# Moving the layer-norm apply and the v eviction to ScalarE, and the v bias behind the weighted sum

### What does this kernel compute?

```python
q = (x @ q_w + q_b)                       # 16 heads of width 8
k, v = split(x @ kv_w + kv_b)
att = softmax(causal(q @ k.T / sqrt(8) + alibi))
y = att @ v                               # per head, then heads joined
x1 = layernorm(x + y @ o_w + o_b)         # (z - mean) / sqrt(var + 1e-5)
# 8 routed experts (top 2 by softmax(x1 @ gate_w.T)) and a shared one,
# each silu(x1 @ gate.T) * (x1 @ up.T) @ down.T, width 352
out = layernorm(x1 + shared(x1) + routed(x1))
```

### Which lines change?

The v eviction (a sum with a broadcast bias in four pieces on VectorE) becomes one copy on ScalarE; the bias is added, one value per partition, when ScalarE evicts the transposed normalised sum. The layer norm is applied by ScalarE as `rstd * z + shift`, out of `z` straight into the kept array, with `shift = -mean * rstd` made by two more small operations of POOL. POOL's copy of the result is gone, and TensorE transposes out of the kept array.

```diff
-        vb = sb("vb", [P, C])
+        vb = sb("vb", [P, 1])
...
-                        pe.wait_ge(S["ln_done"], st.at(-1, 12, 12))
-                        transposes([x1_tiles[:, i, :] for i in range(QT)], "x1T_ps")
+                        pe.wait_ge(S["x1_done"], st.at(-1, 4, 4))
+                        transposes([keep["x1"][:, (st.number - 1) * QT + i, :] for i in range(QT)], "x1T_ps")
...
 # ScalarE
+                    elif name == "v":
+                        act.wait_ge(S["v_ps"], st.at(1, 1, 1))
+                        if st.every or st.number + 1 >= 2:
+                            act.wait_ge(S["pv_ready"], st.at(-1, 4, 4))
+                        copy(vaug[st.par(1)][:, :, :, 0:HD], misc[:].rearrange("p (i h d) -> p i h d", i=QT, d=HD), "v_ready")
                     elif name == "yn":
                         act.wait_ge(S["ynT_ps"], st.at(-1, 1, 1))
-                        copy(ynT[:], misc[:], "ynT_ready")
+                        act.activation(ynT[:], misc[:], ACT.Identity, bias=vb[:, 0:1]).then_inc(S["ynT_ready"], 1)
+                    elif name == "ln":
+                        act.wait_ge(S["rstd_ready"], st.at(-1, 2, 2))
+                        act.wait_ge(S["shift_ready"], st.at(-1, 2, 2))
+                        for i in range(QT):
+                            act.activation(keep["x1"][:, (st.number - 1) * QT + i, :], z[:, i, :], ACT.Identity,
+                                           bias=shift[:, i:i + 1], scale=rstd[:, i:i + 1]).then_inc(S["x1_done"], 1)
...
 # GpSimd, after rstd
-                            elif item == "x1t" and st.has(-1):
-                                pool.wait_ge(S["ln_done"], st.at(-1, 12, 12))
-                                pool.tensor_copy(keep["x1"][:, bass.ds((st.number - 1) * QT, QT), :],
-                                                 x1_tiles[:]).then_inc(S["x1_kept"], 1)
+                                pool.tensor_tensor(minus_mean[:].unsqueeze(2), mean_var[:, :, 0:1], minus_one[:].unsqueeze(2),
+                                                   ALU.mult).then_inc(S["shift_ready"], 1)
+                                pool.wait_ge(S["rstd_ready"], st.at(-1, 2, 2))
+                                pool.wait_ge(S["shift_ready"], st.at(-1, 2, 1))
+                                pool.tensor_tensor(shift[:], minus_mean[:], rstd[:], ALU.mult).then_inc(S["shift_ready"], 1)
...
 # VectorE
-                    elif name == "v":
...
-                        for i in range(QT):
-                            ins = dve.tensor_tensor(
-                                vaug[st.par(1)][:, i, :, 0:HD],
-                                misc[:, i * P:(i + 1) * P].rearrange("p (h d) -> p h d", d=HD),
-                                vb[:].rearrange("p (h d) -> p h d", d=HD), ALU.add)
-                        ins.then_inc(S["v_ready"], 1)
...
-                    elif name == "ln":
-                        dve.wait_ge(S["rstd_ready"], st.at(-1, 2, 2))
-                        for i in range(QT):
-                            dve.tensor_scalar(x1_tiles[:, i, :], x1_tiles[:, i, :], mean_var[:, i, 0:1], rstd[:, i:i + 1],
-                                              ALU.subtract, ALU.mult).then_inc(S["ln_done"], 1)
```

### What does the profiler show before the change?

One profiled execution on the slowest core, in us unless ns is written; L12 is line 12 of the kernel. 1 busy time (PEld: TensorE's weight loads), 2 busy tenths in 40 slices (PEclk: granted clock), 3 DMA queues, 4 the chain that ended last, 5 costly groups with the idle time before them and its releaser, 6 DMA issues. The chain is left out here.

```text
span 1520.0 us, 30289 instructions
## 1 busy us (share of the span) xinstructions
PE 1208.2 (79%) x9443; PEld 855.8 (56%) x9444; DVE 855.9 (56%) x2155; ACT 770.0 (51%) x1659; POOL 605.3 (40%) x1064
## 2 busy tenths in 40 slices
PE   3799999999999999999853101189899989999776
PEld 1445555455555455555323000078799979999665
DVE  3878877778877778877334000035433325554566
ACT  1266666666666666666721000046566646666332
POOL 0144444434444434443424777500000025552677
PEclk9799999999999999999976555589899989999998
DMA  6643443343443343442105111100122223332232
GB/s 164 139 110 83 108 113 77 93 110 85 98 115 85 89 103 88 96 108 56 32 17 156 54 54 54 40 23 20 39 59 58 58 59 98 105 103 80 66 81 77
DMA packets 144008, 123.63 MB, mean 81 GB/s; under 512 B 21625, under 2 KB 130361, under 8 KB 143674
## 3 DMA queue, kind: packets, MB, share of 16 engines
q1 hardware_dynamic: 128350, 99.14, 26.0%
q0 software_dynamic: 8192, 16.79, 3.9%
q10 hardware_dynamic: 7356, 6.29, 1.7%
HBM read 73.14 MB, written 44.04 MB: 77 GB/s over the span
## 5 line engine op out<-in xcount | busy, mean ns | idle before, releaser
L528 ACT ACTIVATE probs<-scores 128x512 f32<-128x512 f32 x640 | 363.6, 594 | 180.6 <-PE scores L444 180.4
L566 POOL TENSOR_SCALAR_AFFINE_SELECT probs<-probs 128x256 f32<-128x256 f32 (+1 forms) x640 | 237.6, 378 | 371.1 <-ACT probs L528 365.9
L426 PE MATMUL maxed<-kstack,qstack 96*128 96x512 bf16 (+3 forms) x1024 | 272.6, 308 | 24.1 <-DMA kstack<-k_parts 20.7
L992 DVE TENSOR_TENSOR e_hid<-e_gate,e_up_ps 128x352 f32<-128x352 f32 x208 | 108.3, 521 | 277.8 <-ACT e_gate L1250 177.3
L444 PE MATMUL scores<-qstack,kstack 128*128 128x512 bf16 (+3 forms) x1024 | 237.5, 300 | 22.7 <-ACT probs L528 17.0
L1173 PE MATMUL e_gate_ps<-e_w_in,e_xT 128*128 (+1 forms) x624 | 163.0, 371 | 94.6 <-issue 57.9
L700 DVE TENSOR_REDUCE maxA<-maxed 128x4 f32<-128x512 f32 x256 | 175.4, 685 | 71.6 <-PE maxed L428 71.1
L1250 ACT ACTIVATE e_gate<-e_gate_ps 128x352 f32<-128x352 f32 x208 | 96.6, 464 | 196.5 <-remote 96.6
L428 PE MATMUL maxed<-causal,identb 128*128 128x128 bf16 x1024 | 196.0, 223 | 0.0
L460 PE MATMUL pv<-probs,vaug 128*32 128x512 f32 (+3 forms) x2048 | 190.3, 445 | 0.0
L426 PEld LDWEIGHTS maxed<-kstack,qstack 96*128 96x128 bf16 x1024 | 101.0, 99 | 149.5 <-issue 59.4
(11 more groups left out here) (160 smaller groups left out, 1751.9 us busy)
## 6 DMA issues: line engine op xcount, KB each, us to landing
qstack<-q_parts SPq DMA_DIRECT2D x64, 288.0 KB
kstack<-k_parts SPq DMA_DIRECT2D x192, 96.0 KB
x_sorted<-zeros SPq DMA_DIRECT2D x32, 288.0 KB, 4.4
e_xs<-x_sorted SPq DMA_DIRECT2D x144, 64.0 KB
y_sorted<-e_raw_down SPq DMA_DIRECT2D x144, 64.0 KB, 1.5
q_parts<-parts SPq DMA_DIRECT2D x16, 384.0 KB
k_parts<-parts SPq DMA_DIRECT2D x48, 128.0 KB
xin<-in_x SPq DMA_DIRECT2D x16, 256.0 KB, 5.1
```

The source lines that it names most:

```text
L426: pe.matmul(bank[:, col:col + (i + 1) * P], q[0:MAX_ROW, h, i * P:(i + 1) * P], ks[0:MAX_ROW, h, 0:(i + 1) * P], start=True, stop=False)
L528: act.activation(probs[g % 2][:, u * T:(u + 1) * T], scores[(UNITS * g + u) % SB][:], ACT.Exp).then_inc(S["exp_done"], 1)
L566: pool.affine_select(out=view, in_=view, compare_op=ALU.is_ge, fill=0.0, base=0, pattern=pattern, channel_multiplier=-1).then_inc(S["maske ...
L992: dve.tensor_tensor(hid[k][:, 0:F], gate[k][:], up_ps[k][:, 0:F], ALU.mult).then_inc(S["hid_done"], 1)
```

### How fast was the old version?

| what | value |
|---|---|
| time, median of 3 runs | 1524.8 us (1522.11 to 1529.29) |
| profiled execution | 1522.05 us, its span 1520.0 us |
| mean granted clock of TensorE | 0.912 of full speed |
| busy over the span: PE / DVE / ACT / POOL | 1208.2 / 855.9 / 770.0 / 605.3 us |
| exponentials, ACT, 128x512 (L528) | 640 of them, 594 ns each |
| a bank of maxima, DVE, 128x512 (L700) | 680 to 685 ns each |
| a 128x128 eviction, ACT (L1253, in the expert stage) | 277 ns each |

### What was expected?

TensorE was taken to bound the attention stage. A 5 us gain at the transposes, less 2.5 for later exponentials, plus 1.5 for maxima and POOL's copy, gave about 4 us less: 1521 us, 8 times in 10 between 1509 and 1532.

### Did it help?

| | before | after |
|---|---|---|
| time, median of 17 runs | 1525.18 us (1522.08 to 1532.86) | 1534.06 us (1530.96 to 1536.53) |
| span of the profiled execution | 1520.0 us | 1529.2 us |
| busy, PE / DVE / ACT / POOL | 1208.2 / 855.9 / 770.0 / 605.3 us | 1210.6 / 821.6 / 802.4 / 602.1 us |
| TensorE still before the transposes of the normed rows, 16 sequences | 23.0 us | 31.3 us |

What follows compares the result with a forecast made beforehand.

Steps and rivals of the forecast that it cites:

- POOL's two operations for the shift: Between the reciprocal root and ScalarE's norm: two operations like its 0.20 us one, about 0.5 us with the waits between.
- TensorE sets the pace: Attention stage, 60 to 760 us: TensorE busy 654.6 of 700 us; only effects on its 45 us of idle time count.
- the one wait to look at: TensorE before transposing the normalised rows: 1.14 us per sequence, about 18 us in all; predicted about 0.3 us shorter each.
- the forecast's sum: From reciprocal root to transposes: 1.6 us after the change against 1.93 before, gaining about 5 us in all.
- ScalarE's four 128x128 pieces of the norm: Norm on ScalarE before the transposes: estimated 1.0 us when following closely, from 0.277 us for one alone.
- the hand-over to TensorE: From the end of ScalarE's norm to the start of the transposes: 0.1 us.
- The exponentials that ScalarE starts later: Exponentials behind the norm start some 1.5 us later; TensorE waits 0.1 to 0.2 us more, 2 to 3 us in all.
- The rival: Delayed exponentials cost TensorE 1.0 us per sequence, nothing gained at the transpose: 16 us more, 1541 us; slower by over 0.5%: 0.17.
- A gain of 1 to 2 us from VectorE's earlier maxima and the end of POOL's copy: Attention stage: VectorE's earlier maxima and POOL no longer copying the result give perhaps 1 to 2 us more.
- the v copy finds room on ScalarE: The moved v copy fits where ScalarE idles while v is computed; no cost was put on it.

### Why was the prediction wrong?

The main cause of the measured outcome: TensorE, which is 93% busy in the attention stage and sets its pace, stands still before the transposes of the first norm's result, and the change lengthened this wait from 23.0 to 31.3 us over the 16 sequences, while the kernel became 8.2 us slower. The wait is longer because the way from the end of POOL's reciprocal root to the transposes grew from 1.93 to 2.41 us per sequence. Three runs show that it is the cause. With ScalarE doing the same work, but the transposes waiting for a second norm done by VectorE, the ratio to the kernel before fell from 1.0054 to 1.0011. With POOL's two operations for the shift left out, so that ScalarE used the plain mean as its bias, it fell to 0.9986. With ScalarE's four pieces replaced by one plain copy, which leaves out the norm's arithmetic, it fell to 0.9944.

Point by point:

- That TensorE sets the pace, so that work taken from VectorE brings nothing by itself, held. VectorE lost 34 us of busy time, and the kernel in which only the v eviction was moved, which takes 0.89 us per sequence off VectorE, ran at 1.0000 times the time before.
- That the one wait to look at is that of the transposes, held. (It was put at 18 us in all from sequences in the middle; it was 23.0, as the last sequence alone waits 4.8 us.) That it would become 0.3 us shorter per sequence did not: it became 0.45 us longer. The step that failed is a term in the forecast's sum for the way from the reciprocal root to the transposes: ScalarE's four 128x128 pieces of the norm, put at 1.0 us. It measured 1.65 us. The estimate came from a plain 128x128 eviction of 277 ns elsewhere in the profile, but these pieces read a bias and a scale per partition and take 479 ns each. With plain copies in place of the four, ScalarE took 0.91 us, and the kernel ran at 0.9964 times the time before.
- In the same sum, POOL's two operations for the shift were put at 0.5 us with their waits, and the hand-over to TensorE at 0.1 us. From the end of the root to the start of ScalarE it was 0.61 us, and then 0.15 us, together 0.16 us more than forecast. The two 0.20 us operations are only part of that 0.61 us; 0.15 us passed between them and 0.09 us from the second to ScalarE (the profile has the first start 0.03 us before the root ends). So the sum was 2.41 us instead of 1.6, against 1.93 before. With 1.65 us in place of 1.0 the forecast's own sum would have been 2.25 us, slower than before by 0.3 us per sequence, 5 us in all.
- The exponentials that ScalarE starts later were put at 2 to 3 us in all. From 100 to 700 us, 13 sequences, TensorE's idle time before score matmuls that is put down to an exponential went from 10.7 to 12.6 us, but its whole idle time before score matmuls only from 14.3 to 14.6 us. The wait of 0.46 us from which this term was worked out is one of a weight load, and weight loads overlap with matmuls in the profile; the weight loads' wait for exponentials stayed the same over those sequences (39.9 and 39.8 us). In the run with the norm done by both engines, 1.7 us are left when the transposes are not late, with 0 inside the interval. So the cost is about what was forecast or less (the interval goes from -0.3 to 3.7 us), and whether it exists is open. The rival, that the delayed exponentials cost TensorE 1.0 us per sequence (1541 us), did not happen.
- A gain of 1 to 2 us from VectorE's earlier maxima and the end of POOL's copy did not appear. VectorE waited instead, up to 2.9 us for one bank of maxima, for a TensorE that stood still.
- That the v copy finds room on ScalarE held: moved alone, it left the time at 1.0000 times that before.

The Trainium skill would have sized the failed term: "ScalarE: Activation LUTs", section "What ACT_TABLE_LOAD costs", puts an ACTIVATE (ScalarE's instruction) on a tile of 128 partitions by N elements, with scale and bias given in the instruction, at 186 ns + 0.833 N ns, adds about 93 ns for each scale or bias read from memory as one value per partition, and lets ACTIVATEs that follow one another overlap by about 93 ns. An estimate from these figures for N = 128 is 293 ns plain, 479 ns with both operands read from memory, and 1.64 us for four of the latter. The traces agree (293 and 479 ns, 1.65 us).

### What carries over to other kernels?

Where the pacing engine waits for a chain, cost the chain from its last fixed event to the release, operation by operation and hand-over by hand-over, in the exact operand form that the new code uses; which engine is less busy says nothing about that latency. Turning `(z - mean) * rstd` into `rstd * z + shift` put two small operations behind the reciprocal root, the longest small step of the chain (1.02 us), and here they cost more than the longer instruction: the way from root to ScalarE is 0.61 us with them and 0.04 us without, against 1.65 us on ScalarE and 1.48 on VectorE for the norm itself. A run that does the work on both engines and changes only whom the consumer waits for, as the one with the norm on both engines (1.0011 in place of 1.0054), separates latency from load in one comparison.

### What did the runs show of the hardware?

A bias and a scale read from memory, one value per partition, cost ScalarE 186 ns on a 128x128 tile (479 against 293 ns); the bias alone cost about 90 ns on the 512-wide eviction of the transposed sum (682 ns in the changed kernel, 594 ns before). The gap between two POOL operations of which the second needs the first's result, with a semaphore between them, was not one number: 0.08 us before the reciprocal root, which waits for one semaphore (502.29 to 502.37), and 0.15 us before the shift, which waits for two (503.56 to 503.71). The operations on 128x4 themselves took 0.20 us, and the reciprocal root 1.02 us. From the end of the norm on ScalarE or VectorE to the start of TensorE's transposes it was 0.14 to 0.15 us in every timeline above.
